# Down-weight casts moved ahead of attention, Wo's PSUM pairs in plain rotation, and the first FFN pairs reordered

## The edit

On the odd core the 22 casts of down weights are issued in one batch ahead of attention's first mask, two in flight, and the other casts are spread over the same steps of attention as before. Wo's half row p always uses bank pair p % 3, and the banks of the FFN are derived from the last three pairs. In the first FFN block the combination of pair 1 begins behind the two sums that it stood in front of; SyncE loads row 2 of pair 1 while it is at the last row of Wo; GpSimd stores the combinations of pair 0 ahead of the last row's rstd, and the four late casts come with pairs 1 to 4. In the second block of the odd core the first pair's wg and wu lie in the odd columns' part of fb, and VectorE waits for fw1 alone; on even cores the waits of VectorE and ACT move from pair 0 to pair 1.

```diff
@@ -46,8 +46,9 @@
         self.ffn = [6, 8] if odd else [6, 6, 6]
         self.foff = [sum(self.ffn[:b]) for b in range(len(self.ffn))]
 
-        skip = (1 - (2 * self.no - 2)) % 3
-        self.opair = [(p + (skip if p >= self.no // 2 * 2 else 0)) % 3 for p in range(2 * self.no)]
+        self.opair = [p % 3 for p in range(2 * self.no)]
+        x, z, y = (2 * self.opair[p] for p in range(2 * self.no - 3, 2 * self.no))
+        self.fbanks = (x, x + 1, 6, 7, z, z + 1, y, y + 1)
         self.obefore = [max([q for q in range(p) if self.opair[q] == self.opair[p]], default=-1) + 1
                         for p in range(2 * self.no)]
         self.stage1()
@@ -158,8 +159,9 @@
 
         ok = [g for g, (h, bi, k, gr, last) in enumerate(self.steps) if h < H - 1 and not self.steps[g + 3][3][3]]
         self.late = 4 if self.odd else 11
-        npc = 8 + 44 + 22 - self.late
-        self.cast_at = {ok[len(ok) * n // npc]: n for n in range(npc)}
+        self.first = 22 if self.odd else 0
+        npc = 8 + 44 + 22 - self.late - self.first
+        self.cast_at = {ok[len(ok) * n // npc]: self.first + n for n in range(npc)}
 
         self.uload, self.uop, self.ustore, self.vload_at = {}, {}, {}, {}
         for h in UNITS:
@@ -322,7 +324,7 @@
 
     def fbank(self, b, k):
 
-        return (0, 1, 6, 7, 2, 3, 4, 5)[(self.start[b] + k) % 8] * 512
+        return self.fbanks[(self.start[b] + k) % 8] * 512
 
     @property
     def ln_step(self):
@@ -417,6 +419,7 @@
 
     row2, s12, s4 = [169984 + 8192, 77824], [169984 + 16384, 86016], [169984 + 24576, 94208]
     row1 = [169984, 198656]
+    c.tfirst = {1: [sb(f"tf{k}", BASE + x, 512, F32) for k, x in enumerate((86528, 90624))]}
     c.row1 = [sb(f"gr1_{s}", BASE + row1[s], 4096, BF16) for s in range(2)]
     c.row2 = [sb(f"gr2_{s}", BASE + row2[s], 4096, BF16) for s in range(2)]
     c.s12 = [sb(f"gs12_{s}", BASE + s12[s], 4096, BF16) for s in range(2)]
@@ -839,7 +842,7 @@
             if b == 0 and n < 2:
                 if n == 0:
                     E.wait_ge(S["ofree"], 2 * K.no)
-                ztrans(K.no - 2 + n, 2048)
+                ztrans(K.no - 2 + n, K.fbank(0, 6))
         down(b, tb)
 
 
@@ -1110,6 +1113,8 @@
         a = 6 * g // 14
         w = K.ffn[b] * 64
         sg, su, vg, vu, wg, wu = (x[:] for x in c.tmp[odd, b][6 * (n % 2):6 * (n % 2) + 6])
+        if odd and b > 0 and n == 0:
+            wg, wu = (x[:] for x in c.tfirst[1])
         s11 = c.tmp[odd, b][12][:]
         X, Xu, Y, Yu, Z, Zu = (c.ps[:, K.fbank(b, k):K.fbank(b, k) + w] for k in range(6))
         h11, h21, h12, h22 = (c.h[odd, b][k][:, n * w:(n + 1) * w] for k in range(4))
@@ -1118,14 +1123,16 @@
         if b == 0 and n == 1:
             for r in range(3):
                 E.wait_ge(S[f"ys{r}"], 16 * ((K.no - r + 2) // 3))
+        if b > 0 and n == 1:
+            E.wait_ge(S["fw0"], 32 * b)
+            E.wait_ge(S["fw1"], 32 * b)
         E.wait_ge(S["gq"], g + 3)
         E.wait_ge(S["ga"], a + 1)
         E.tensor_tensor(vg, Y, sg, op=ALU.add).then_inc(S["gd"], 1)
         E.wait_ge(S["gq"], g + 4)
         E.wait_ge(S["ga"], a + 2)
         E.tensor_tensor(vu, Yu, su, op=ALU.add).then_inc(S["gd"], 1)
-        if b > 0 and n == 0:
-            E.wait_ge(S["fw0"], 32 * b)
+        if b > 0 and n == 0 and odd:
             E.wait_ge(S["fw1"], 32 * b)
         E.wait_ge(S["gq"], g + 5)
         E.tensor_tensor(wg, Z, sg, op=ALU.add).then_inc(S["gd"], 1)
@@ -1133,9 +1140,7 @@
         E.tensor_tensor(wu, Zu, su, op=ALU.add).then_inc(S["gd"], 1)
         if b == 0 and n == 0:
             y_row(K.no - 1)
-            E.wait_ge(S["zrd"], K.no - 1)
-            E.wait_ge(S[f"ys{(K.no - 2) % 3}"], 16 * ((K.no - 2) // 3 + 1))
-        if b == 0 and n + 1 < NP:
+        if b == 0 and 0 < n < NP - 1:
             w_combine(n + 1, 0)
         if ln:
             ln_add(0)
@@ -1145,6 +1150,10 @@
         E.wait_ge(S["gq"], g + 8)
         E.wait_ge(S["gd"], g + 4)
         E.tensor_tensor(wu, Yu, wu, op=ALU.add).then_inc(S["gd"], 1)
+        if b == 0 and n == 0:
+            E.wait_ge(S["zrd"], K.no - 1)
+            E.wait_ge(S[f"ys{(K.no - 2) % 3}"], 16 * ((K.no - 2) // 3 + 1))
+            w_combine(1, 0)
         if b == 0 and n + 1 < NP:
             w_combine(n + 1, 1)
         E.wait_ge(S["gq"], g + 9)
@@ -1156,7 +1165,7 @@
         if ln:
             ln_add(1)
         if b == 0 and n < 2:
-            zevac(K.no - 2 + n, 2048)
+            zevac(K.no - 2 + n, K.fbank(0, 6))
         if odd and b > 0 and n == 14:
             E.wait_ge(S["so"], 16 * K.foff[b])
         E.wait_ge(S["ga"], a + 3)
@@ -1506,6 +1517,9 @@
         if b == 0 and n == 1:
             for r in range(3):
                 E.wait_ge(S[f"ys{r}"], 16 * ((K.no - r + 2) // 3))
+        if b > 0 and n == 1 and not odd:
+            E.wait_ge(S["fw0"], 32 * b)
+            E.wait_ge(S["fw1"], 32 * b)
         if b > 0 or n > 0:
             copies(b, n)
         if b > 0 and n == 0:
@@ -1647,6 +1661,8 @@
     for n, m in K.w_at.get(0, []):
         E.wait_ge(S["kqf"], m)
         w_load(n)
+    for n in range(K.first):
+        cast(n)
     select(0)
     select(1)
     for g in range(K.ng):
@@ -1659,16 +1675,16 @@
             cast(K.cast_at[g])
 
 
-    for u in range(2 * K.no):
+    for u in range(2 * K.no - 1):
         rstd()
-    late = 0
     for n in range(NP):
+        if n == 1:
+            rstd()
         for k, r in enumerate((4, 5, 6, 2)):
             E.wait_ge(S["sc"], 4 * n + k + 1)
             E.dma_start(d["sgu"].ap()[n, k], g_first(c, n, r)).then_inc(S[f"ss{n % 2}"], 16)
-        if late < K.late:
-            cast(74 - K.late + late)
-            late += 1
+        if 0 < n <= K.late:
+            cast(73 - K.late + n)
     for u in range(K.no):
         rstd()
 
@@ -1806,6 +1822,10 @@
             row2_load(0)
             row1_load(0)
             row1_load(1)
+        if u == K.no - 1:
+            E.wait_ge(S["ys" + str((K.no - 3) % 3)], 16 * ((K.no - 3) // 3 + 1))
+            E.wait_ge(S["zrd"], K.no - 2)
+            row2_load(1)
         E.wait_ge(S["yadd"], u + 1)
         E.dma_start(yscr[u], c.x3[odd][u % 3][:]).then_inc(S[f"ys{u % 3}"], 16)
         if u >= 8:
@@ -1869,9 +1889,6 @@
     def y_load(t):
         E.dma_start(c.ylast[odd][t][:], yscr[K.foff[last] + t]).then_inc(S[f"yl{t}"], 16)
 
-    E.wait_ge(S["ys" + str((K.no - 3) % 3)], 16 * ((K.no - 3) // 3 + 1))
-    E.wait_ge(S["zrd"], K.no - 2)
-    row2_load(1)
     for b, tb in enumerate(K.ffn):
         for n in range(NP):
             if b == 0:
```

## The program it belongs to

```python
def _L0_attn_ref(x, Wq, Wk, Wv, Wo):
    q = (x @ Wq).reshape(B, T, H, Dh)      # B 4, T 4096, D 2048, H 16, Dh 128; k, v alike
    scores = jnp.einsum('bthd,bshd->bhts', q, k)
    scores = scores * jnp.tril(jnp.ones((T, T), dtype=scores.dtype))
    attn = jax.nn.softmax(scores / T ** 0.5, axis=-1)
    out = jnp.einsum('bhts,bshd->bthd', attn, v).reshape(B, T, H * Dh)
    return out @ Wo

def _L0_ffn_ref(x, gate_w, up_w, down_w, gate_s, up_s, down_s):   # INTER 5632
    g = jnp.einsum('th,ih->ti', xf, gate_w) * gate_s
    u = jnp.einsum('th,ih->ti', xf, up_w) * up_s
    hdn = jax.nn.silu(g) * u
    out = jnp.einsum('ti,hi->th', hdn, down_w) * down_s

x = x + _layernorm(_L0_attn_ref(_layernorm(x), Wq, Wk, Wv, Wo))
x = x + _layernorm(_L0_ffn_ref(_layernorm(x), gate_w, up_w, down_w, gate_s, up_s, down_s))
```

## Where the time went without the edit

| | |
|---|---|
| time, median of 3 runs | 3537.55 us (3524.59 to 3694.07) |
| profiled execution, its own time | 3538.7 us |
| span of its slowest core (core 5) | 3536.9 us |
| spans of the odd cores 1, 3, 5, 7 | 3534.4, 3535.7, 3536.9, 3518.8 us |
| spans of the even cores 0, 2, 4, 6 | 3376.4, 3389.5, 3384.3, 3382.1 us |
| busy on core 5: PE, DVE, ACT, POOL | 96%, 58%, 37%, 10% |
| mean granted TensorE clock, core 5 | 0.984 |

### Profiler output for the unedited kernel

How to read it: one execution, slowest core, us unless ns; L and a number is a source line. 1 busy time by engine, 2 the same in 40 slices (tenths; PEclk the granted TensorE clock), 3 DMA queues, 4 the chain that set the end, 5 groups by cost and what they waited for, 6 DMA issues and landing times.

```text
span 3536.9 us, 53450 instructions; the slowest of 8 cores (3376.4 to 3536.9 us)
## 1 busy us (share of the span) xinstructions
PE 3396.8 (96%) x17692; PEld 1683.5 (48%) x17692; DVE 2043.0 (58%) x2701; ACT 1322.5 (37%) x1734; POOL 358.4 (10%) x673
## 2 busy tenths in 40 slices
PE   6999999989989999999989988999999999999997
PEld 3444444544445555555544445666444444444443
DVE  4332006868768888887786666666445444433446
ACT  3333116756657777777772221111000122111001
POOL 1100001111111111111111111111000000000002
PEclk9999999999999999999999999999999999999998
DMA  7432514778667666677654467666687777544546
GB/s 207 143 130 96 116 37 69 132 130 142 126 124 144 143 140 152 149 122 94 85 166 176 161 208 240 233 233 246 213 270 234 215 210 220 157 153 149 154 152 269
DMA packets 237699, 578.24 MB, mean 163 GB/s; under 512 B 109744, under 2 KB 126128, under 8 KB 211120
## 3 DMA queue, kind: packets, MB, share of 16 engines
q1 hardware_dynamic: 194016, 402.74, 36.4%
q0 software_dynamic: 21840, 148.91, 23.2%
q10 hardware_dynamic: 21568, 23.08, 1.9%
HBM read 544.26 MB, written 210.76 MB: 213 GB/s over the span
## 4 chain that ended last, share of the span: by engine, by line
PE 86%; DMA 6%; DVE 3%; issue 2%; ACT 1%; POOL 1%; SPq 0%; DVEq 0%; ACTq 0%; POOLq 0%
PE ps L766 25%; PE ps L598 16%; PE ps L548 12%; PE ps L819 12%; PE ps L616 7%; PE ps L636 7%; PE ps L711 6%; DMA sdw<-vh 1%; DMA gr<-guc 1%; DVE acc L923 1%; DMA vh<-dwc 1%; DMA xs<-x 1%; PE ps L513 1%; DMA dw<-sdw 1%; DMA vh<-vscr 1%
## 5 line engine op out<-in xcount | busy, mean ns | idle before, releaser
L1398 ACT ACTIVATE P<-ps 128x1024 bf16<-128x1024 f32 (+2 forms) x752 | 738.0, 984 | 395.7 <-PE ps L616 288.6
L923 DVE TENSOR_TENSOR acc<-acc,P 128x1024 f32<-128x1024 f32 (+4 forms) x752 | 744.1, 989 | 81.0 <-ACT P L1398 10.9
L598 PE MATMUL ps<-xT_o,wr_o 128*128 128x512 bf16 (+1 forms) x3072 | 751.8, 371 | 2.3 <-ACT kh L1389 0.4
L766 PE MATMUL ps<-z,gw 128*128 128x512 bf16 x2464 | 532.1, 379 | 3.0 <-DVE tmp L1131 3.0
L616 PE MATMUL ps<-qh_o,kh 128*128 128x512 bf16 (+1 forms) x1760 | 436.1, 342 | 29.4 <-ACT P L1398 28.8
L548 PE MATMUL ps<-wv,xT_o 128*128 128x512 bf16 x2048 | 451.7, 381 | 7.6 <-DMA wv<-wv 7.6
L598 PEld LDWEIGHTS ps<-xT_o,wr_o 128*128 128x128 bf16 x3072 | 298.4, 98 | 313.5 <-issue 14.7
L636 PE MATMUL ps<-P,vh 128*128 128x512 bf16 (+1 forms) x1760 | 435.1, 341 | 8.2 <-POOL P L1642 7.8
L766 PEld LDWEIGHTS ps<-z,gw 128*128 128x128 bf16 x2464 | 241.0, 98 | 293.9 <-issue 3.5
L548 PEld LDWEIGHTS ps<-wv,xT_o 128*128 128x128 bf16 x2048 | 199.9, 98 | 245.4 <-issue 13.5
L819 PE MATMUL ps<-dw,F 128*128 128x512 bf16 x1232 | 267.4, 379 | 0.6 <-DMA dw<-sdw 0.6
(11 more groups left out here) (126 smaller groups left out, 2539.2 us busy)
## 6 DMA issues: line engine op xcount, KB each, us to landing
guc<-gu POOLq DMA_DIRECT2D x44, 1024.0 KB, 12.2
gr<-guc SPq DMA_DIRECT2D x44, 1024.0 KB, 8.5
gw<-sgu SPq DMA_DIRECT2D x88, 512.0 KB, 4.4
dw<-sdw SPq DMA_DIRECT2D x80, 512.0 KB, 5.2
sgu<-gs POOLq DMA_DIRECT2D x66, 512.0 KB, 5.9
gw<-guc SPq DMA_DIRECT2D x66, 512.0 KB, 4.9
xs<-x SPq DMA_DIRECT2D x30, 1024.0 KB, 5.4
dw<-dwc SPq DMA_DIRECT2D x60, 512.0 KB, 4.9
```

What stands on the lines that cost most here:

```text
L598: t = E.matmul(c.ps[:, b:b + w], c.wr[odd][n % 3][:, i * 128:(i + 1) * 128], xT[:, i, src:src + w], start=i == 0, stop=i == 15)
L766: t = E.matmul(c.ps[:, bk:bk + w].rearrange("p (t c) -> p t c", c=128), wt[:, gu * 1024 + k * 128:gu * 1024 + (k + 1) * 128], zf[:, k], st ...
L923: E.tensor_tensor(c.acc[:, dst:dst + w], c.acc[:, dst:dst + w], P[:, src:src + w], op=ALU.add).then_inc(S["zs"], 1)
L1398: E.activation(c.P[g % 6][:, 0:nc], c.ps[:, b:b + nc], AF.Exp, scale=1.0 / 64.0).then_inc(S["edone"], 1)
```

## Timing with the edit

Change in run time: +2.8%.

The changed kernel takes 3632.77 us (median of 4 runs) against 3537.55 us. The ratio is 1.028, with a 95% interval of 1.023 to 1.033: it is slower by 2.8%. The times here are medians of all executions, while each ratio leaves out executions in which the cores of one die ran at a lower clock than the others.

What follows compares the result with a forecast made beforehand. TensorE, busy 96% of the span on the odd cores, which end last, was taken as the bound. Savings of 24 + 6.7 + 6.8 + 5 + 3.0 = 45.5 us from 3537.5 gave 3492 us, between 3468 and 3520.

Steps and rivals of the forecast that it cites:

- the strongest way to a slower kernel: Ahead of attention: GpSimd held by the 22 casts delays the masks, kernel near 3590 us; slower by over 2% given 0.03.
- 7.2 us a cast: Batch ahead of attention: 7.2 us for each MB, so 22 casts take 158 us after 364 us, ending before the first mask.
- The 3590 us that I named for masks 75 us late: Batch ahead of attention: at 12 us a cast, masks come some 75 us late and the kernel ends near 3590 us.
- Fewer casts in the heads, 24 us counted: Attention: 48 casts instead of 70 shorten TensorE's waits for ACT's exponentials (28.8 us) and vh (9.1 us), 24 of 37.9 us.
- Wo's banks, 6.7 us: Wo: plain rotation never uses one bank pair twice in a row, so the single wait for the eviction goes, 6.7 us.
- First FFN block, 6.8 + 5 us counted: First FFN block: VectorE's combination of pair 1 no longer delays sums, 6.8 us; 5 us of the 9.8 us silu wait goes.
- Second block, 3.0 us: Second FFN block: the first pair's sums wait only for the earlier store, saving 3.0 us.

## Looking back

### Why the prediction was wrong

The forecast was 3492 us, in a range of 3468 to 3520, from a gain of 45.5 us; the kernel took 3632.77 us, 95 us more than before. The main cause is the batch of 22 casts that the odd cores issue ahead of attention, two in flight. It runs over the last 43 pieces of V, whose 128 KB stores to DRAM then land after a median of 64.4 us between 400 and 500 us instead of 1.9; ACT has four store buffers, so it waits, PSUM fills, and TensorE waits 141.6 us at the V product on core 5, where it waited for no eviction before. With the waits its granted clock fell from 1.00 to 0.70 over 364 to 600 us, which made the matmuls there 19.0 us longer, and the first mask came 160.6 us later. After it 76.8 us came back. With the batch taken out and all else kept the kernel took 3507.9 us; with the batch alone on the kernel before, 3663.27 us. The two agree: the batch, with what it gives back in the heads, costs about 125 us by the medians (138 and 114 us by the two ratios).

Point by point:

- **The step that failed: the sum has no term for what the batch costs the stage that makes V, and the strongest way to a slower kernel was put on GpSimd and the masks.** The term measured 160.6 us on core 5. I weighed the batch against the engine that issues it and asked only whether it ends before the first mask. I never asked who else used the DMA engines between 364 and 507 us. The trace before had the answer: 43 stores of V issued in that time, landing after 2.1 us in the median, with only four buffers behind them. The same trace had the warning: the seven waits of ACT for a store in this stretch (25.7 us) come right behind a few large loads and the first cast, where a store takes up to 17.9 us.
- **7.2 us a cast**, so that GpSimd would be done at 522 us, was mis-sized. 7.2 us was the engines' time for 1 MB, a cast is 1.05 MB, and in the batch 1 MB took 93.9 / 12.03 = 7.8 us. The first two casts also landed slowly beside the loads issued with them: the third was issued at 401 us, the other 19 followed at 8.9 us each, and GpSimd was done at 569 us on core 5. The first mask was due at 551.8 us, so the masks would have been late as well. In the changed kernel this is hidden behind the V wait. It came to light when the V stores were freed: 28.0 us with casts in short packets (3525.44 us), and 98.3 us with one cast in flight (3573.19 us). The 3590 us that I named for masks 75 us late also left the gain in the heads out: with it the sum is 3492 + 75 = 3567 us.
- **Fewer casts in the heads, 24 us counted**: the mechanism held and the size was too small. From the first mask to Wo core 5 gained 42.7 us. The wait for the exponentials fell from 28.8 to 4.1 us and the one of 9.1 us for vh went, 33.8 us together; another 8.3 us are matmuls that ran faster, 1257.5 us of them at a mean granted clock of 0.98 before and 1249.2 us at 1.00 after. With a dummy batch of the same casts in front and all 70 real ones left in the heads the wait for the exponentials was 17.2 to 29.7 us on the four odd cores and the kernel took 3657.18 us. The heads took 1293.5 to 1299.4 us there, 1266.2 to 1266.8 us in the changed kernel and 1287.4 to 1309.2 us before, so it is mainly the number of casts that does it.
- **Wo's banks, 6.7 us**: right. The wait is gone. The stage is 9.6 us shorter on core 5, since besides the wait its 1092 matmuls took 204.3 us at a mean granted clock of 1.00 instead of 207.3 us at 0.98.
- **First FFN block, 6.8 + 5 us counted**: the 6.8 us wait is gone and the 9.8 us wait is 2.1, so 7.7 and not 5 us. From the first gate product of this block to that of the second, core 5 gained 632.4 - 609.6 = 22.8 us. That is 8.3 us beyond the two waits: the same matmuls took 602.7 us at a mean granted clock of 1.00 instead of 608.4 us at 0.98, and smaller waits shrank by 2.5 us.
- **Second block, 3.0 us**: the wait no longer appears in the trace, but a wait of 2.4 us for a load of combined weights (gw from sgu) stands near it, and from the first gate product of this block to the end core 5 gained 1.7 us.

Together the edits at Wo and in the FFN are worth 29.6 us by the kernel without the batch (ratio 0.989, 0.985 to 0.994), where 21.5 were counted. What the sum left out in these stages, as in the heads, is that a wait taken away also gives back some of the clock.

The mechanism of the starved stores was narrowed down by two kernels. With the same 22 casts in packets of 2 KB instead of 22 KB, and the DMA engines as full, the stores landed in 12.0 us and the wait at V was 5.2 us. With the long packets but one cast in flight, the stores landed in 11.8 us and that wait was 0 on core 5. So full engines are not enough, nor are long packets: the stores starve where long packets stand ready without a gap.

The Trainium skill, in "DMA: Bandwidth & Descriptors", section "Queues, rings and completion order", says that each DMA engine goes round-robin between the queue rows that have work, a whole packet at a time. By that rule a store, which goes out in packets of about 0.9 KB, waits out one cast packet of 22 KB at each turn. The run with short packets agrees (64.4 us became 12.0), and the run with one cast in flight agrees in that an idle cast queue costs no turn. How many store packets go in one turn no run here shows.

### What to carry to other kernels

Before a block of DMAs is moved into a quiet stretch, list the transfers that live there and how many buffers stand behind them: a stretch in which the engines are a fifth busy can still hang on a 2 us latency. What mattered here for a small store on another queue was the packet length of its neighbours and whether their queue ever ran dry, more than how full the engines were, so try cutting large DRAM to DRAM copies into short runs, or keeping one in flight, if they must overlap. Neither beat leaving the batch out: 3525.44 and 3573.19 us against 3507.9. An engine that issues such a batch in program order delays everything behind it in its own program: remove the first wait and look at what stood behind it. And count a removed wait of TensorE as a little more than its length where the granted clock falls after it.

### What the runs showed of the hardware

- A 128 KB store in packets of 0.9 KB, up to four of them in line, lands after 64.4 us in the median beside a queue of 22 KB packets that never runs dry, after 12.0 us beside one of 2 KB packets, and after 1.9 us with no casts in flight (all from 400 to 500 us).
- Loads in packets of 256 bytes were held up too. Two loads of 1 MB (vh from vscr) issued by SyncE at 398 us, while two casts were always in flight, landed after 198.5 and 201.5 us; with the casts in 2 KB packets after 92.1 and 162.0 us, with one cast in flight after 16.1 and 29.7 us, and in the kernel before after 8.2 and 13.6 us.
- Shorter packets did not make the casts cheaper: the 22 casts kept GpSimd until 599 us instead of 569, while many more stores went out beside them.
- The batch on one core slowed the transfers of its neighbour. From 400 to 500 us cores 4 and 5 moved 193 and 62 GB/s before and 136 and 133 GB/s after, though core 4's program is the same there and its DMA engines were busier (0.85 and 0.96). What the two cores share is not shown by these runs.
